# Two linear layers with gated LoRA: x1 kept in fp32 and split later, all sums of quarters on VectorE

## What was changed

x1 goes to the scratch once, in fp32. The add of a quarter writes into one of four stage buffers of half the former size (the "21" quarter is copied there by ScalarE), and ScalarE's queue issues the store, one for each buffer. The second layer loads x1 in fp32 and splits it there, two copies and two subtractions for each row. All sums of quarters are made on VectorE. Their places in the order of each engine, and those of the gates, of the adds of p1 and of the adds of quarters, are new.

```diff
-    x1_kept = nc.dram_tensor("x1_kept", [NB, P, 2, M, T], F32, kind="Internal").ap()
+    x1_kept = nc.dram_tensor("x1_kept", [NB, P, M, T], F32, kind="Internal").ap()
+        def kept_slot(e):
+            return stage[:].rearrange("p a (b f) -> p (a b) f", b=2)[:, e % KEPT]
 # SyncE: keep() and keep_all() between the loads are gone
+            for item in LOADS:
                 load(item)
...
+            for n in range(NW1):
                 load_w1(n)
 # GpSimd: make_t1, make_t3, make_s4, make_t4, sum_bd, make_s1 are gone; the same on VectorE, as
+            def make_s4(r):
+                dve.wait_ge(s2_done, r + 1)
+                a12 = quarter_w(3, r)
+                nc.vector.tensor_tensor(a12, a12, s2_sum(r), ALU.subtract).then_inc(s4_done, 1)
 # VectorE, add_up
+                e = quarter_at(s, quarter, r)
+                if e >= KEPT:
+                    dve.wait_ge(kept[e % KEPT], e // KEPT * 16)
                 part = (sums2 if quarter == "12" else sums13)[:, r]
-                nc.vector.tensor_tensor(part, side_bank(s, r), part, ALU.add).then_inc(summed_up, 1)
-            def x1_low(s, quarter, r):
...
+                nc.vector.tensor_tensor(kept_slot(e), side_bank(s, r), part, ALU.add).then_inc(summed_up, 1)
+            def x1_low(row):
+                for j in range(2):
+                    dve.wait_ge(x1_hi_done, 2 * row + j + 1)
+                    nc.vector.tensor_tensor(x1_place(row, 1)[:, j], x1_place(row, 1, tokens_f)[:, j],
+                                            x1_place(row, 0)[:, j].bitcast(F32), ALU.subtract).then_inc(x1_ready, 1)
 # VectorE, the order in the first span
             low(("u", 6, 2))
-            low(("u", 6, 3))
+            for t in range(XT):
+                make_t3(0, t)
+                if t == 0:
+                    low(("u", 6, 3))
             lows("u", 7)
-            turn(("b",))
+            for r in range(HM):
+                make_s4(r)
             lows("x", 0, 7)
-            low(("b",))
-            for r in range(HM):
-                add_p1(0, r)
             dve.wait_ge(setup, 4)
             make_gates(0)
+            add_p1(0, 0)
+            add_p1(0, 1)
+            turn(("b",))
+            make_s1(0)
+            low(("b",))
+            add_p1(0, 2)
+            add_p1(0, 3)
+            make_s1(1)
+            make_s1(2)
             gT_low(0)
+            make_s1(3)
             def span(s):
                 if s == 0:
                     lows("u", 5)
-                lows("x", s, 5)
+                low(("x", s, 5, 0))
+                for r in range(HM):
+                    add_up(s, "11", r)
+                low(("x", s, 5, 1))
...
                 if s:
                     turn_w1(0)
                     turn_w1(1)
...
-                for r in range(HM):
-                    add_up(s, "11", r)
-                x1_low(s, "11", 0)
-                x1_low(s, "11", 1)
 # VectorE, second layer
             for n in range(10, NW1):
                 turn_w1(n)
                 low_w1(n - 1)
+                if n % M == 5:
+                    x1_low(n // M)
 # ScalarE
+            def keep(s, quarter, r):
...
+                act.dma_start(x1_kept[row:row + HALF // T, :, m, :].rearrange("n p t -> p n t"),
+                              kept_slot(e).rearrange("p (n t) -> p n t", t=T)).then_inc(kept[e % KEPT], 16)
+            def copy_c21(s, r):
+                e = quarter_at(s, "21", r)
+                act.wait_ge(lora_done, e + 1)
+                act.wait_ge(kept[e % KEPT], e // KEPT * 16)
+                nc.scalar.activation(kept_slot(e), main_bank(s, r), ACT.Copy).then_inc(c21_copied, 1)
 # ScalarE, load_x1
-                for low in range(2):
-                    at = (row % 2) * XT + 2 * low
-                    act.dma_start(tokens[:, at:at + 2].bitcast(F32).rearrange("p s f -> p (s f)"),
-                                  x1_kept[row, :, low].rearrange("p m t -> p (m t)"))\
-                        .then_inc(x1_loaded[row % 2], 16)
+                act.dma_start(x1_place(row, 1, tokens_f).rearrange("p s f -> p (s f)"),
+                              x1_kept[row].rearrange("p m t -> p (m t)")).then_inc(x1_loaded[row % 2], 16)
+            def x1_high(row):
+                act.wait_ge(x1_loaded[row % 2], (row // 2 + 1) * 16)
+                for j in range(2):
+                    nc.scalar.activation(x1_place(row, 0)[:, j], x1_place(row, 1, tokens_f)[:, j],
+                                         ACT.Copy).then_inc(x1_hi_done, 1)
 # ScalarE, second layer, after put_out(o)
-                if o % (2 * TT) == 2 * TT - 1 and o // (2 * TT) + 2 < NB:
-                    load_x1(o // (2 * TT) + 2)
+                row, last = o // (2 * TT), o % (2 * TT)
+                if last == 1 and row + 1 < NB:
+                    x1_high(row + 1)
+                if last == 2 * TT - 1 and row + 2 < NB:
+                    load_x1(row + 2)
 # TensorE, second layer
-                pe.wait_ge(x1_loaded[row % 2], (row // 2 + 1) * 2 * 16)
+                pe.wait_ge(x1_ready, 2 * (row + 1))
```

More of the change, by code:

```diff
@@ L63, in cond_resid_kernel @@
     OUTS = 4
+    KEPT = 4
     RAW = 3
@@ L86, in cond_resid_kernel @@
     PIECES += [("x", 0, 6, t) for t in range(XT)] + [("u", 6, r) for r in range(HM)]
-    PIECES += [("u", 7, r) for r in range(HM)] + [("x", 0, 7, k) for k in range(HM)] + [("b",), ("bd",)]
+    PIECES += [("u", 7, r) for r in range(HM)] + [("x", 0, 7, k) for k in range(HM)] + [("b",)]
     for i in (5, 4, 3):
+        PIECES += [("bd",)] if i == 4 else []
         PIECES += [("u", i, r) for r in range(HM)] + [("x", 0, i, k) for k in range(HM)]
@@ L306, in cond_resid_kernel @@
         summed_up = sem("summed_up")
+        c21_copied = sem("c21_copied")
+        kept = [sem(f"kept{s}") for s in range(KEPT)]
         x1_hi_done = sem("x1_hi_done")
-        x1_lo_done = sem("x1_lo_done")
-        kept = [sem(f"kept{s}") for s in range(2)]
+        x1_ready = sem("x1_ready")
         x1_loaded = [sem(f"x1_loaded{s}") for s in range(2)]
@@ L342, in w1_turn, with x1_place @@
             return weights_f[:, at:at + D]
+        def x1_place(row, low, of=tokens):
+            at = (row % 2) * XT + (0 if low else 2)
+            return of[:, at:at + 2]
         def x1_part(row, low):
-            at = (row % 2) * XT + 2 * low
-            return tokens[:, at:at + 2].rearrange("p s (m f) -> p (s m) f", m=HM)
+            return x1_place(row, low).rearrange("p s (m f) -> p (s m) f", m=HM)
         def raw_tile(slot):
@@ L386, in load_w1 @@
                 fill(item, w1_rows[bass.ds(ids[n // M] * D, D), :].rearrange("(q m s) d -> m s q d", m=M, s=S)[n % M])
[L388 to L398, removed]
-                for r in range(HM):
-                    keep(s, quarter, r)
-            for item in LOADS[:LOADS.index(x_item(1, 0, RAW))]:
+            for item in LOADS:
                 load(item)
@@ L546, in lows, with make_t1 @@
                     low((kind, *which, r))
+            def make_t1(s, t):
+                dve.wait_ge(transposed, TURN_AT[x_item(s, 1, t)] + 1)
+                dve.wait_ge(featured, featured_at(s, 0, t) + 1)
+                dve.wait_ge(lo_done, PIECE_AT[("x", 1, 1, HM - 1) if s else ("xt", t)] + 1)
+                nc.vector.tensor_tensor(half_x(0, t, 0), half_x(1, t, 0), half_x(0, t, 0), ALU.subtract)\
+                    .then_inc(t1_done, 1)
             def make_t2(s, k):
@@ L557, in make_t2, with make_t3, make_t4, sum_bd @@
                 nc.vector.tensor_tensor(dst, b22, t1, ALU.subtract).then_inc(t2_done, 1)
[L559 to L562, removed]
+            def make_t3(s, t):
+                dve.wait_ge(featured, featured_at(s, 1, t) + 1)
+                dve.wait_ge(t1_done, s * XT + t + 1)
+                nc.vector.tensor_tensor(half_x(1, t, 0), half_x(1, t, 1), half_x(1, t, 0), ALU.subtract)\
+                    .then_inc(t3_done, 1)
+            def make_t4(s, k):
+                dve.wait_ge(t2_done, s * HM + k + 1)
+                if s == 0:
+                    b21 = half_x(0, k, 1).rearrange("p (m f) -> p m f", m=HM)
+                    t2 = t2_early[:, :, k * P:(k + 1) * P]
+                else:
+                    b21, t2 = quarter_x(0, HM + k), unit(1, 6, k, 1, ring_f)
+                nc.vector.tensor_tensor(b21, b21, t2, ALU.subtract).then_inc(t4_done, 1)
+            def sum_bd():
+                nc.vector.tensor_tensor(bd_sum, b_turned[:, 0:HALF], b_turned[:, HALF:D], ALU.subtract)\
+                    .then_inc(bd_summed, 1)
+            def make_s1(r):
+                dve.wait_ge(s3_done, r + 1)
+                dve.wait_ge(s2_done, r + 1)
+                a21, a22 = quarter_w(5, r), quarter_w(4, r)
+                nc.vector.tensor_tensor(a21, a21, a22, ALU.add).then_inc(s1_done, 1)
+            def make_s4(r):
+                dve.wait_ge(s2_done, r + 1)
+                a12 = quarter_w(3, r)
```

(172 more changed lines are left out.)

91 lines of the change are left out of this document (5 added, 86 removed).

## What the kernel has to compute

```python
# x [8,256,1024]; W [1024,1024]; Wr [8,1024]; A [8,16,1024]; B [8,1024,16]; weight [16,1024,1024]
# layer 0, with language_ids [8]
base = einsum('btd,od->bto', x, W)
logits = einsum('btd,ed->bte', x, Wr) + 5.0 * one_hot(language_ids)[:, None]
topw, topi = top_k(logits, 2)
gates = sum(one_hot(topi, 8) * softmax(topw)[..., None], axis=-2)
h = einsum('btd,erd->bter', x, A)
x1 = x + base + 2.0 * einsum('bter,bte,eor->bto', h, gates, B)
# layer 1, with adapter_ids [8]
out = x1 + einsum('bsi,boi->bso', x1, weight[adapter_ids])
```

## Where the time went without the edit

| | before |
|---|---|
| median of the runs | 460.09 us |
| the profiled execution: own time / span | 459.13 us / 457.3 us |
| granted TensorE clock, mean | 0.963 of full speed |
| PE busy | 410.3 us (90%) |
| DVE busy | 316.0 us (69%), 399 instructions |
| ACT busy | 168.9 us (37%), 239 instructions |
| POOL busy | 93.1 us (20%), 109 instructions |
| DMA moved | 89.57 MB; HBM read 64.00 MB, written 25.17 MB |

### One profiled run, no edit

How to read it: one execution, slowest core, us unless ns; L and a number is a source line. 1 busy time by engine, 2 the same in 40 slices (tenths; PEclk the granted TensorE clock), 3 DMA queues, 4 the chain that set the end, 5 groups by cost and what they waited for, 6 DMA issues and landing times.

```text
span 457.3 us, 6030 instructions
## 1 busy us (share of the span) xinstructions
PE 410.3 (90%) x1920; PEld 342.6 (75%) x1920; DVE 316.0 (69%) x399; ACT 168.9 (37%) x239; POOL 93.1 (20%) x109
## 2 busy tenths in 40 slices
PE   8999895789999999948999986969889699989896
PEld 8989684568888888837888865858778487868685
DVE  3899999787619359289475377958779593969610
ACT  2343340455203333255243144534435252535311
POOL 0144399000000910000100012203132121312000
PEclk9999999789999999987999997998999899999999
DMA  8976410034395730034777999999999999999831
GB/s 192 219 212 163 141 47 0 0 116 161 120 236 187 218 68 2 0 90 145 180 241 266 335 285 265 262 346 265 312 271 310 294 298 305 283 328 265 268 93 46
DMA packets 88433, 89.57 MB, mean 196 GB/s; under 512 B 7730, under 2 KB 86098, under 8 KB 86354
## 3 DMA queue, kind: packets, MB, share of 16 engines
q1 hardware_dynamic: 68992, 63.99, 53.0%
q10 hardware_dynamic: 19410, 25.21, 17.5%
HBM read 64.00 MB, written 25.17 MB: 195 GB/s over the span
## 4 chain that ended last, share of the span: by engine, by line
DMA 30%; PE 23%; DVE 20%; SPq 13%; issue 7%; ACT 2%; POOL 2%; ACTq 1%; DVEq 0%
DMA raw<-in_L_cond_weight_dram 13%; SPq L362 11%; DMA x_kept<-stage 8%; DMA tokens<-x_kept 6%; PE banks L1119 5%; PE banks L1121 5%; PE banks L1120 5%; PE banks L1216 3%; PE banks L1218 2%; PE banks L1217 2%; SPq L394 2%; DVE weights_f L652 2%; DVE tokens_f L530 2%; DVE tokens L542 2%; POOL raw L449 2%
## 5 line engine op out<-in xcount | busy, mean ns | idle before, releaser
L1119 PE MATMUL banks<-ring,weights 128*128 128x512 f32 x192 | 77.4, 403 | 11.9 <-DVE sums L636 9.9
L1216 PE MATMUL banks<-weights,tokens 128*128 128x512 f32 x176 | 69.6, 395 | 8.9 <-DMA tokens<-x_kept 8.9
L652 DVE STREAM_TRANSPOSE weights_f<-raw 128x1024 f32<-128x1024 f32 x42 | 52.0, 1240 | 33.3 <-POOL raw L449 32.9
L449 POOL TENSOR_TENSOR raw<-raw,ident 128x128 f32<-128x128 f32 x50 | 34.0, 681 | 190.4 <-DMA raw<-in_L_cond_weight_dram 165.8
L967 ACT ACTIVATE weights<-weights_f 128x1024 fp32r<-128x1024 f32 x44 | 46.4, 1060 | 66.2 <-DVE weights_f L652 62.2
L1218 PE MATMUL banks<-weights,tokens 128*128 128x512 f32 x176 | 69.2, 393 | 0.0
L1217 PE MATMUL banks<-weights,tokens 128*128 128x512 f32 x176 | 69.1, 393 | 0.0
L658 DVE TENSOR_TENSOR weights<-weights_f,weights 128x1024 fp32r<-128x1024 f32 x44 | 53.2, 1211 | 0.6 <-ACT weights L967 0.3
L1119 PEld LDWEIGHTS banks<-ring,weights 128*128 128x128 f32 x192 | 37.3, 194 | 20.7 <-issue 8.0
L1120 PE MATMUL banks<-tokens,weights 128*128 128x512 f32 x128 | 51.5, 402 | 0.0
L1121 PE MATMUL banks<-ring,turned_w 128*128 128x512 f32 x128 | 51.4, 401 | 0.0
(11 more groups left out here) (110 smaller groups left out, 670.0 us busy)
## 6 DMA issues: line engine op xcount, KB each, us to landing
raw<-in_L_cond_weight_dram SPq DMA_DIRECT2D x168, 128.0 KB, 6.8
x_kept<-stage SPq DMA_DIRECT2D x64, 256.0 KB, 2.8
tokens<-x_kept ACTq DMA_DIRECT2D x16, 1024.0 KB, 11.1
ring_f<-in_L_cond_weight_dram SPq DMA_DIRECT2D x88, 128.0 KB, 7.6
raw<-in_x_dram SPq DMA_DIRECT2D x64, 128.0 KB, 3.2
out_dram<-sums ACTq DMA_DIRECT2D x32, 256.0 KB, 8.8
raw<-in_L_cond_W_dram SPq DMA_DIRECT2D x32, 128.0 KB, 3.2
raw<-in_L_cond_A_dram SPq DMA_DIRECT2D x4, 128.0 KB, 2.9
```

Of the source, the lines that this page charges most:

```text
L449: nc.gpsimd.tensor_tensor(spot, spot, ident[:].rearrange("p (q j) -> p q j", q=Q), ALU.add)\
L652: nc.vector.transpose(w1_turn(n).rearrange("p (m q s) -> p q m s", m=M, q=Q), raw_tile(SLOT[item]).rearrange("p (q m j) -> p q m j", q=Q, ...
L1119: nc.tensor.matmul(ps, u_hi, x_hi, start=first and k == 0, stop=False, skip_group_check=True)
L1216: nc.tensor.matmul(l1_bank(o), x_hi, w_hi, start=m == 0, stop=False)
```

## Expected

The prediction took TensorE to bound the kernel, so only its gaps could be won. Its terms, 5 + 8 + 4 + 9 = 26 us off 460, gave 434 us, 8 times in 10 between 422 and 449.

## Measured

New time over old: 0.9152, so faster.

The kernel takes 419.27 us (median of 4 runs, 418.74 to 420.57) against 458.24 us before (the three runs of the table above and a fourth of 456.38 us): 0.9152 of the time before, with a 95% interval of 0.909 to 0.9214. Ratios here leave disturbed runs out, so they can differ from the ratio of the medians.

A forecast was written before the change was run, and what follows sets the result against it.

The forecast's parts named there:

- Only its gaps can be won: Whole kernel: TensorE is busy for 410 of 457 us, so only its idle gaps can be shortened.
- 9 us for the shorter loads: Second layer, TensorE's 15.3 us of waits for x1: loads shrink from 2 MB to 1 MB a row, 9 us won.
- 4 us for a pause at its start: Start of the second layer: the 5.6 us pause, laid to low parts of x1 passing two stage buffers, falls by 4 us.
- The adds of quarters no longer behind four weight transposes and low parts of x1: Before the products that wait for these adds: the 9.9 us of waits go, 8 us counted.
- The 7.6 us wait for the gates: TensorE's wait for the gated features: faster VectorE splits and work moved behind the gates win 5 us.
- twice the time: VectorE's 128x512 splits beside GpSimd's sums: 1.23 us each, twice 0.6 us; eight splits get back about 0.5 us each.
- The strongest way to the other side: Second layer: VectorE becomes the limit, 19 us of x1 splits on the path, 11 us won elsewhere: 468 us; slower, chance 0.05.

## Looking back

### Why the forecast was right in direction and too small

The kernel became 39.0 us faster; 26 us had been forecast, as a sum of four terms. The main cause is that the second layer, a stretch paced by DMA, now moves 1 MB less for each row. With that alone, the loads of x1 halved in the kernel before, the time fell from 458.4 to 436.3 us; with the bytes of x1 doubled again in the kernel after, it rose from 419.3 to 442.7 us. The rest lies mostly in the order of the adds of quarters (put back alone: 11.0 us slower) and the sums on VectorE instead of GpSimd (put back alone: 6.4 us slower). 22.1 + 11.0 + 6.4 = 39.5 us lies close to 39.0, but in part by luck: the first of these was taken on the kernel before and the others on the kernel after, and the traces show 19.1 us won in the second layer, 10.3 us just ahead of it, and 11.2 us up to there, of which the sums explain 7.0 and the rest of the change, never put back alone, 4.2.

- **"Only its gaps can be won", since TensorE was busy for 410 of 457 us: wrong.** Its waits fell by 28.3 us, and its busy time by 12.1 us. Busy time held matmuls at the half clock that follow long waits (0.50 at 204 to 212 us), and the sum had no term for them. In the first layer they were on the path: with the adds back behind the weight transposes, a wait of 7.55 us and the dozen matmuls at half clock behind it made 10.0 us, and the second layer started 10.4 us later. In the Trainium skill, "TensorE: Matmul & The Clock Gate", section "HAM oscillation — how this bites in real kernels", waits for DMA that let the clock drop are told as a cost on top of the wait. The trace agrees for this wait in the first layer, though it was one for VectorE (2.4 us beside 7.55 us), and does not for the second layer, see the next point.
- **The second layer, 9 us for the shorter loads and 4 us for a pause at its start: the term that missed most.** It won 19.1 us (202.2 to 183.1). It was priced by the 15.3 us that PE waits for x1, part of it given back for the split. The bytes give the better price: before, a row of 7.34 MB took 25.6 us with the 16 DMA engines busy throughout (share 1.10, 296 GB/s). At that rate the 6.29 MB of after take 21.2 us, and PE's matmuls 21.8 us; the pitch became 22.9 us. With the loads alone halved in the kernel before, the layer took 181.2 us, and with the traffic doubled in the kernel after 201.8 us. The waits at half clock hid this, since PE, slowed, filled time that it would else have waited: dummy matmuls that kept the clock up in those waits left rows 1 to 3 at 81.0 us against 81.5, and the kernel took 462.0 us beside 458.5, so a faster TensorE would have gained nothing there. The pause of 5.6 us, too, was laid to another cause, low parts of x1 passing through two stage buffers. It stood ahead of the second row, at 278.0 us, and with the loads halved and the two buffers kept it was 1.0 us.
- **The adds of quarters no longer behind four weight transposes and low parts of x1, 8 of 9.9 us: right cause, too small.** The waits did go (single ones of 1.4 us and less stand there now), and with them the half clock behind them: the kernel took 11.0 us more with the adds of the second span alone put back behind the weights.
- **The 7.6 us wait for the gates, 5 us: right causes, too small.** The forecast named two: GpSimd's sums slow VectorE's splits down, and work moved behind the gates lets them come earlier. With the sums back on GpSimd the kernel took 6.4 us more, VectorE's splits 1775 ns instead of 684, and the gates came 6.5 us later than in the kernel after, yet still 4.9 us earlier than before the change, by its other parts. Up to the last transpose of the second span 11.2 us were won, 2.3 us of them a wait for the first span's adds. The sum took "twice the time" from a mean over a stretch (1232 ns) in which only part of the splits met GpSimd; the eight ahead of the gates took 1778 and 1626 ns, 2.6 and 2.4 times as long, and gave back about 1 us each instead of 0.5. The Trainium skill, "SBUF — State Buffer", section "Who interferes with whom", says that a VectorE instruction with two inputs in SBUF contends with a GpSimd instruction that reads SBUF, and that one with at most one SBUF input does not, outside the modes that use two ports. The trace agrees: the splits took 1778 ns, and the adds with one operand in PSUM 678 ns in the same stretch.
- **The strongest way to the other side, VectorE as the limit of the second layer with 19 us on the path: it did not come, yet it is near.** The splits of x1 are there (16 of 1309 ns) and VectorE is busy for 124.8 of 138 us, from 116.4 of 153.5 before. PE waits 7.6 us for them, 0.7 to 2.5 us a row, and VectorE itself waits 15.3 us for ScalarE's copies of x1 ahead of them. The idle time that was feared to be unusable came from late weights, and the weights came earlier once the DMA had fewer bytes: with the loads of x1 halved and nothing else changed, VectorE's idle before its weight transposes fell from 44.4 to 25.4 us.
- **The stores of x1 moved to ScalarE's queue** were given no term, and rightly: with the stores back on SyncE's queue at their old places the kernel took 419.5 us.

With the traffic of x1 doubled in the kernel after, 5.2 us were also lost ahead of the second layer, which the halved loads in the kernel before did not win there (it started at 250.5 us in both). Which share of that is the doubled stores and which the doubled early loads was not tried.

### What to carry to other kernels

Price a stretch whose DMA engines are busy throughout by its new bytes over the rate measured before, and compare that with the engine's own time; the waits of TensorE understate it when it runs at half clock in between. A run that changes the bytes and nothing else is the test, since the DMA share stood near 1 in the kernel after as well (0.99). Where nothing else paces TensorE, a long wait costs more than its length, by the matmuls at half clock behind it: 10.0 us for one of 7.55 us here. An elementwise operation given to GpSimd beside a busy VectorE has two prices, its own and that of VectorE's operations meanwhile.

### What the runs showed of the hardware beyond what was expected

- With two operands in SBUF a 128x512 operation of VectorE took 684 ns alone and 1775 to 1778 ns beside GpSimd's sums of 1638 to 1740 ns.
- A dozen matmuls after a wait of 7.55 us started 0.43 us apart instead of 0.23, while after waits of up to 2.5 us in the kernel after they did not.
- The 16 DMA engines were busy throughout the second layer at 296 GB/s before the change and nearly so (0.99) at 268 GB/s after it: a full share did not stand for one rate.
- Moving 256 KB stores between two queues changed nothing (419.54 and 419.27 us), though one of the queues also carried all loads of weights.
